# A transformer tower with a two-of-eight expert layer: another order of the work with other buffers and fewer small products, and expert results weighted in their steps and added to the output rows in memory

**Trace summary.** The page is one execution under the profiler, slowest core; times in us unless marked ns, Lnnn a source line. Parts: engine busy times, 40 slices in busy tenths (PEclk is TensorE's granted clock), DMA queues, the critical chain, the costliest instruction groups (busy, mean ns, idle before and its releaser), DMA issues.

```text
span 1228.0 us, 21058 instructions
## 1 busy us (share of the span) xinstructions
PE 1080.5 (88%) x7536; PEld 894.8 (73%) x7536; DVE 660.0 (54%) x2040; ACT 445.0 (36%) x892; POOL 270.6 (22%) x292
## 2 busy tenths in 40 slices
PE   5578899999999999999999998873799999999970
PEld 5466687787787787787787786752688888888860
DVE  2154677677677677677777777553122222222217
ACT  0233444445435434534534534320432323323220
POOL 2111023133133132232232121113022221222210
PEclk9688999999999899999999999885899999999995
DMA  9200000000000000000000000000241124111118
GB/s 310 89 7 7 1 8 14 8 21 11 11 21 11 11 21 4 17 21 2 20 20 1 14 14 1 13 14 25 75 130 45 50 86 131 45 45 46 49 51 293
DMA packets 37250, 54.16 MB, mean 44 GB/s; under 512 B 6354, under 2 KB 31252, under 8 KB 37172
## 3 DMA queue, kind: packets, MB, share of 16 engines
q1 hardware_dynamic: 21204, 22.35, 6.3%
q0 software_dynamic: 8160, 16.79, 4.2%
q10 hardware_dynamic: 7808, 13.98, 3.4%
HBM read 34.73 MB, written 18.37 MB: 43 GB/s over the span
## 4 chain that ended last, share of the span: by engine, by line
PE 73%; DVE 16%; DMA 3%; issue 3%; ACT 2%; SPq 1%; POOL 0%; DVEq 0%; ACTq 0%; POOLq 0%
PE ring L649 12%; PE ring L489 8%; PE ring L350 7%; PE ring L358 6%; PE heads L637 5%; PE heads L525 5%; DVE mb L1071 4%; PE heads L640 3%; PE heads L517 3%; PE ring L637 3%; PE ring L587 3%; PE ring L394 2%; PE ring L342 2%; PE ring L410 2%; PE ring L457 2%
## 5 line engine op out<-in xcount | busy, mean ns | idle before, releaser
L810 POOL TENSOR_TENSOR sm<-sm,const 128x2 f32<-128x2 f32 (+2 forms) x64 | 56.1, 877 | 533.6 <-DVE sm L938 334.7
L857 POOL DMA_INDIRECT expert_results<-y,goes_to x74 | 71.0, 959 | 263.0 <-DVE goes_to L1180 230.6
L1071 DVE TENSOR_REDUCE mb<-heads 128x4 f32<-128x1024 f32 x96 | 113.0, 1220 | 16.1 <-PE heads L517 16.1
L740 ACT ACTIVATE prob<-heads 128x1024 f32<-128x1024 f32 x96 | 93.0, 1021 | 39.6 <-PE heads L525 39.3
L489 PE MATMUL ring<-xT,w_qk 128*128 128x256 f32 x384 | 101.6, 419 | 1.1 <-ACT xT L668 1.1
L489 PEld LDWEIGHTS ring<-xT,w_qk 128*128 128x128 f32 x384 | 77.7, 210 | 26.2 <-issue 10.7
L1157 DVE COPY goes<-kq 128x4 f32<-128x4 f32 x38 | 6.5, 170 | 142.0 <-PE ring L621 142.0
L649 PE MATMUL ring<-early,prob 128*128 128x192 f32 x480 | 81.3, 326 | 0.0
L649 PEld LDWEIGHTS ring<-early,prob 128*128 128x128 f32 x480 | 77.5, 190 | 0.0
L649 PE MATMUL ring<-arena,prob 128*128 128x192 f32 x408 | 69.5, 326 | 1.1 <-ACT prob L770 1.1
L350 PE MATMUL ring<-xT,m_qk 128*128 128x256 f32 x256 | 65.0, 399 | 4.4 <-ACT xT L676 2.0
(11 more groups left out here) (237 smaller groups left out, 2258.1 us busy)
## 6 DMA issues: line engine op xcount, KB each, us to landing
kq<-expert_rows SPq DMA_DIRECT2D x38, 194.0 KB, 2.5
arena<-in_e_w ACTq DMA_DIRECT2D x8, 576.0 KB, 5.0
early<-expert_results ACTq DMA_DIRECT2D x8, 384.0 KB, 7.1
kq<-expert_results ACTq DMA_DIRECT2D x8, 384.0 KB, 7.1
arena<-in_e_w SPq DMA_DIRECT2D x4, 576.0 KB, 10.1
expert_rows<-idle SPq DMA_DIRECT2D x8, 194.0 KB, 9.5
expert_results<-y,goes_to POOLq DMA_INDIRECT x74, 2.3
kq<-in_e_w ACTq DMA_DIRECT2D x2, 576.0 KB, 4.1
```

The lines of the kernel that those rows point to most:

```text
L740: last = nc.scalar.activation(prob[:, 2 * pair:2 * pair + 2, :, :].rearrange("p i t n -> p (i t n)"), heads[:, 2 * pair:2 * pair + 2, :].r ...
L810: nc.gpsimd.tensor_tensor(x[:, at + width:at + 2 * width], x[:, at:at + width], K["power"][:, 0:width], ALU.pow).then_inc(pool_done, 1)
L857: nc.gpsimd.indirect_dma_start(out=dram_y, out_offset=bass.IndirectOffsetOnAxis(ap=goes_to[:, t_:t_ + 1], axis=0), in_=ey[:, t_ * D:(t_ + ...
L1071: last = nc.vector.tensor_reduce(mb[p][:].rearrange("p t (i x) -> p i t x", x=32)[:, 2 * pair:2 * pair + 2, :, HD], heads[:, 2 * pair:2 * ...
```

**Starting point.**

| | us |
|---|---|
| median of 3 runs | 1228.03 |
| lowest, highest | 1227.91, 1230.42 |
| profiled execution | 1229.76 |
| its span in the trace | 1228.0 |
| PE busy | 1080.5 (88%) |
| DVE busy | 660.0 (54%) |
| ACT busy | 445.0 (36%) |
| POOL busy | 270.6 (22%) |

**Task.**

```python
def _L0_tok_ref(...):      # per batch: embedding, one-head attention, feed forward
    y = emb[x] + pos_encoding(...)
    attn = softmax(einsum('bsh,bth->bst', y @ Wq + bq, y @ Wk + bk))
    y = layernorm2d(y + einsum('bst,bth->bsh', attn, y @ Wv + bv) @ Wo + bo, ln1_w, ln1_b)
    return layernorm2d(y + gelu((y @ W1 + b1) @ W2 + b2), ln2_w, ln2_b)
# _L0_attn_ref: the 16 best of the last 128 positions, the previous one and a phrase mean
def _L0_ffn_ref(...):      # 12-head attention, then the experts
    x = x + _attention(_layer_norm(x, ln1_g, ln1_b), qkv_w, qkv_b, proj_w, proj_b)
    xn = _layer_norm(x, ln2_g, ln2_b).reshape(B * N, C)
    top_logits, top_idx = top_k(xn @ gate_w, 2)
    top_gates = softmax(top_logits)
    y = gelu(einsum('td,edh->teh', xn, w1) + b1)      # 8 experts, 192 -> 768 -> 192
    return x + einsum('ted,te->td', einsum('teh,ehd->ted', y, w2) + b2, gates)
h = _L0_tok_ref(x, ...)
h = h + _L0_attn_ref(_layernorm(h), ...)
h = h + _L0_ffn_ref(_layernorm(h), ...)
```

**Modification.** Four things change. (1) The rounds are replaced by one sorted order for each engine: each task has a time within its batch, each batch a time at which it begins, and the waits for PSUM banks are derived from that order. The bank assignment is new, `xT` has three buffers in place of two, and the copy of `qk2` goes from DVE to ACT. (2) At the beginning `ids` and `const` are loaded first, the embedding gathers are issued ahead of the presets, only folds 0 and 1 come before the first task, and the wait for the idle rows moves to the first scatter. (3) Fewer small products: the phrase score takes two in place of four (POOL adds its two halves first), the ranks two in place of five. (4) A row carries its logit gap as a third extra column (`e` to the gap, from POOL); each step weights its results and adds them by an accumulating indirect DMA to the output, into which `base` has been stored batch by batch. The stage that read results back is gone, and the output has 256 further rows for idle slots.

```diff
-PE_BEAT = ["o2.3", "qk1.2", "qk2.2", "S0.2", "yT.0", "stat2.1", "proj.3", ...]
+START = (0.00, 1.18, 2.34, 3.52, 4.69, 5.86, 7.04, ..., 16.41, 17.59)
+PE_AT = {"yT": 0.057, "q1": 0.263, "v1": 0.606, "s1": 0.735, ..., "proj": 4.079, "x2T": 4.608, "logit": 5.046, "rank": 5.466}
...
+def steps(at):
+    return [(name, n) for _, n, name in sorted((START[n] + x, n, name) for name, x in at.items() for n in range(B))]
...
-        xT = two("xT", [P, 2, S])
+        xT = [sb(f"xT_{k}", [P, 2, S]) for k in range(3)]
...
         def _(sp):
+            sp.dma_start(ids[:], A["ids"]).then_inc(ids_loaded, 16)
+            sp.dma_start(const[:], A["const"]).then_inc(consts_loaded, 16)
             for k, dst, name in tower:
...
+            for n in range(B):
+                sp.wait_ge(pool_done, pool_count["base", n])
+                sp.dma_start(out[n * S:(n + 1) * S, :].rearrange("(t p) d -> p t d", p=P),
+                             base[n % 2][:].rearrange("p (t d) -> p t d", d=D)).then_inc(base_stored[n % 2], 16)
...
-            for k, (lhsT, rhs, n_chunks, width, _, _) in enumerate(folds):
...
-            pe.wait_ge(loaded, n_loaded)
-            pe.wait_ge(pool_preset, 1)
+            fold(0)
+            fold(1)
+            pe.wait_ge(consts_loaded, 16)
...
+            def bank(name, by, value):
+                if BANK[name] in emptied:
+                    pe.wait_ge(*emptied[BANK[name]])
+                emptied[BANK[name]] = (by, value)
...
                 for t in range(NT):
-                    for c in range(2):
-                        nc.tensor.matmul(ring[:, BANK["v2"], NT * D + t:NT * D + t + 1], pr[p][:, c, t * P:(t + 1) * P],
-                                         K["ones"][:, 0:1], start=(c == 0), stop=(c == 1))
+                    nc.tensor.matmul(ring[:, BANK["v2"], NT * D + t:NT * D + t + 1], pr[p][:, 0, t * P:(t + 1) * P],
+                                     K["ones"][:, 0:1], start=True, stop=True)
...
-                nc.tensor.matmul(r_[:, 0:NE], K["before"], cnt[p][:, 0, :], start=True, stop=True)
-                nc.tensor.matmul(r_[:, NE:2 * NE], K["before"], cnt[p][:, 1, :], start=True, stop=False)
-                nc.tensor.matmul(r_[:, NE:2 * NE], K["ones"], cnt[p][:, 0, :], start=False, stop=True)
-                nc.tensor.matmul(r_[:, 2 * NE:3 * NE], K["ones"], cnt[p][:, 0, :], start=True, stop=False)
-                nc.tensor.matmul(r_[:, 2 * NE:3 * NE], K["ones"], cnt[p][:, 1, :], start=False,
-                                 stop=True).then_inc(pe_done, 1)
+                nc.tensor.matmul(ring[:, BANK["rank"], 0:NE], K["before"], both_t[p][:], start=True, stop=True)
+                nc.tensor.matmul(ring[:, BANK["rank"], NE:2 * NE], K["ones"], both_t[p][:], start=True, stop=True).then_inc(pe_done, 1)
...
             def scatter(e, t, g):
...
                     nc.gpsimd.indirect_dma_start(
-                        out=dram_y, out_offset=bass.IndirectOffsetOnAxis(ap=goes_to[:, t_:t_ + 1], axis=0),
-                        in_=ey[:, t_ * D:(t_ + 1) * D], in_offset=None).then_inc(y_scattered, 16)
+                        out=out, out_offset=bass.IndirectOffsetOnAxis(ap=goes_to[:, t_:t_ + 1], axis=0),
+                        in_=ey[:, t_ * D:(t_ + 1) * D], in_offset=None, compute_op=ALU.add).then_inc(y_scattered, 16)
                 pool.wait_ge(y_scattered, g * 32 + 32)
...
-                nc.vector.scalar_tensor_tensor(goes_f[:], goes[:, :, 1], K["expert"][:, e:e + 1], goes[:, :, 0],
-                                               ALU.not_equal, ALU.add).then_inc(goes_done, 1)
+                nc.vector.scalar_tensor_tensor(weight[:, 0, :], goes[:, :, 1], K["expert"][:, e:e + 1], goes[:, :, 2],
+                                               ALU.is_equal, ALU.max)
+                nc.vector.tensor_copy(weight[:, 4, :], goes[:, :, 0])
+                link_g(nc.vector.tensor_scalar(weight[:, 1, :], goes[:, :, 2], 1.0, None, ALU.add), g, 1)
+                link_g(nc.vector.reciprocal(weight[:, 2, :], weight[:, 1, :]), g, 2)
+                nc.vector.tensor_tensor(weight[:, 3, :], weight[:, 0, :], weight[:, 2, :], ALU.mult).then_inc(v_chain, 1)
                 spread(g + 1)
                 dve.wait_ge(y_psum, g + 2)
                 dve.wait_ge(y_free, g + 1)
...
+                for t_ in range(NT):
+                    last = nc.vector.tensor_scalar(ey[:, t_ * D:(t_ + 1) * D], ey[:, t_ * D:(t_ + 1) * D],
+                                                   weight[:, 3, t_:t_ + 1], None, ALU.mult)
+                last.then_inc(y_ready, 1)
...
-            with dve.Fori(0, B // BACK) as n:   # and the loops of ACT and SP that go with it
-                ...
```

More of the change, by code:

```diff
@@ L44 @@
 CONSTS = {"ident": 128, "ones": 128, "mean": 128, "before": 128, "pos": 384, "mask": 384, "seq": 384,
[L45 to L55, removed]
@@ L62 @@
[L62 to L72, removed]
@@ L75, in counts @@
-def counts(beat):
-    return {step: k + 1 for k, step in enumerate(x for x in steps(beat) if x[0] not in ("gather", "place"))}
+          "phrase": 256, "real": 2, "expert": 8, "region": 8, "place": B * NT, "idle": NT, "power": 4, "euler": NT}
+START = (0.00, 1.18, 2.34, 3.52, 4.69, 5.86, 7.04, 8.21, 9.38, 10.56, 11.72, 12.89, 14.07, 15.24, 16.41, 17.59)
+PE_AT = {"yT": 0.057, "q1": 0.263, "v1": 0.606, "s1": 0.735, "p1T": 0.824, "a1": 0.884, "stat1": 0.982, "y1T": 1.080,
[4 rows of a table added]
+ACT_AT = {"yT": 0.069, "q1": 0.276, "v1": 0.674, "p1": 0.804, "p1T": 0.836, "y1T": 1.197, "gelu": 1.371, "hT": 2.047,
+          "ph": 2.089, "q2": 2.130, "v2": 2.222, "pv": 2.255, "e2": 2.308, "wT": 2.429, "xT": 2.715, "qk0": 2.756,
+          "v3": 2.872, "qk1": 2.968, "qk2": 2.979, "P0": 3.007, "oc0": 3.172, "P1": 3.386, "oc1": 3.701, "P2": 3.764,
+          "oc2": 3.880, "x2T": 4.692}
@@ new lines @@
+DVE_AT = {"s1": 0.768, "R1": 0.905, "st1": 1.013, "y1": 1.045, "R2": 1.545, "st2": 1.761, "y2": 1.900, "h": 1.987,
[3 rows of a table added]
+POOL_AT = {"y": 0.023, "gather": 0.253, "r1": 1.040, "r2": 1.777, "r3": 1.981, "phr": 2.171, "r4": 2.628, "r5": 4.237,
+           "base": 4.247, "place": 5.564}
+BANK = {"yT": 2, "q1": 2, "v1": 1, "s1": 0, "p1T": 0, "a1": 0, "stat1": 2, "y1T": 3, "f": 3, "stat2": 0, "hT": 2,
+        "ph": 1, "q2": 2, "q3": 3, "s2": 0, "v2": 2, "pv": 1, "wT": 1, "sum": 0, "xT": 1, "qk0": 0, "v3": 2, "qk1": 1,
+        "qk2": 0, "m0": 3, "o0": 1, "m1": 1, "o1": 0, "m2": 1, "o2": 0, "proj": 2, "x2T": 2, "logit": 3, "rank": 3}
@@ L80, in block_kernel, with counts @@
+def steps(at):
+    return [(name, n) for _, n, name in sorted((START[n] + x, n, name) for name, x in at.items() for n in range(B))]
+def counts(at):
+    return {step: k + 1 for k, step in enumerate(x for x in steps(at) if x[0] not in ("gather", "place"))}
 def block_kernel(nc, A, out):
@@ L130, in block_kernel @@
         e_affine = sb("e_affine", [P, 2, 2])
-        base = sb("base", [P, B, NT * D])
-        gates = sb("gates", [P, B, NT, 2])
+        base = two("base", [P, NT * D])
         logit_gap = sb("logit_gap", [P, B, NT])
@@ L163, in block_kernel @@
         lg = two("lg", [P, NT, NE])
-        cnt = two("cnt", [P, NT, NE])
+        cnt, both_t = two("cnt", [P, NT, NE]), two("both_t", [P, NE])
         pos_e = two("pos_e", [P, NT, NE])
@@ L181, in block_kernel @@
         eh = prob[:].rearrange("p i t n -> p (i t) n")
[L182 to L186, removed]
+        goes, weight = sb("goes", [P, NT, AT]), sb("weight", [P, 5, NT])
+        goes_to = sb("goes_to", [P, NT], u32)
         def small(s, at, n=1):
@@ L198, in block_kernel @@
         pe_done, act_done, dve_done, pool_done = sem("pe_done"), sem("act_done"), sem("dve_done"), sem("pool_done")
-        pe_count, act_count, dve_count, pool_count = (counts(x) for x in (PE_BEAT, ACT_BEAT, DVE_BEAT, POOL_BEAT))
+        pe_count, act_count, dve_count, pool_count = (counts(x) for x in (PE_AT, ACT_AT, DVE_AT, POOL_AT))
         gathered = [sem(f"gathered_{s}") for s in SLOTS]
@@ L208, in block_kernel @@
         v_chain, d_chain = sem("vector_chain"), sem("vector_links")
-        back_there, back_free, summed, final_stored, final_free = (
-            [sem(f"{x}_{k}") for k in range(BACK)] for x in ("back_there", "back_free", "summed", "final_stored", "final_free"))
-        gap_exp = sem("gap_exp")
+        base_stored = [sem(f"base_stored_{s}") for s in SLOTS]
         def each_step(eng, body, first=None):
@@ L228, in total_steps, with beats @@
                     + eng.value_load(steps_of[0:1, 2 * NE - 1:2 * NE], min_val=0, max_val=MAX_STEPS - 1))
[L230 to L236, removed]
+        def beats(at, chain):
+            chains, following = {}, {}
+            for name, n in steps(at):
+                if n not in chains:
+                    chains[n] = chain(n)
+                    following[n] = next(chains[n])
                 assert following[n] == name, (n, name, following[n])
-                following[n] = next(at[n], None)
```

(145 more changed lines are left out.)

185 lines of the change are left out of this document (87 added, 98 removed), and 7 rows, old and new, of tables (DVE_AT, PE_AT).

**Forecast.** TensorE was taken to bound both large stages, the rounds and the expert steps. Beginning, products and end summed to 1228 - 14 - 13 - 32 = 1169, taken as 1168 us, range 1143 to 1205 us.

**After the run.** Change in run time: -6.4%.

The changed kernel takes 1149.52 us (median of 4 runs, 1148.3 to 1151.76) against 1228.76 us before: a ratio of 0.9356, with an interval of 0.9337 to 0.9375. It is 79 us faster.

A forecast was written before the change was run, and what follows sets the result against it.

The forecast's parts named there:

- The order: Rounds: the new order has at most 7 us in 200 of idle to win, may cost at both ends: 0.
- Five fewer products a batch: Rounds: five products fewer per batch, 5 x 16 x 0.2 = 16 us, of which about 13 reach the end.
- The beginning: Start: both waits go, first task at about 18 us instead of 34.9, three folds come back later; net -14 us.
- The end: After the last scatter: all 34 us go, weighting and a slower landing give 2 us back; net -32.
- The steps: Expert steps: weighting off TensorE's path, loop 6.7 of 8.57 us, accumulating write free up to about 4.2 us landing, expected 3.5.
- the way to the other side: Expert steps: accumulating write lands after 6.5 us or more, 36 steps add 80 us, about 1248 us; slower: 0.06.

**Why the prediction was right in direction and too small in size.**

Main cause, as measured: of the 79 us (1228.76 to 1149.52 us), the order of the work in the rounds (the stretch in which the batches run through their tasks) with its bank assignment gives 26 us, the shorter end 26 us, the earlier beginning some 15 us, and the thinned products 12 to 15 us. The prediction had 1168 us, a gain of 60. It missed the first of these.

**The order, forecast at 0 us: wrong.** The step argued that PE was busy for 192.9 of 200 us in the steady part, so at most 7 us in 200 could be won. The busy share indeed did not rise. But busy time isn't work. The kernel before ran with a granted clock of 0.96 to 0.98 over 110 to 700 us, as the clock fell to the lower of its two levels (1.2 in place of 2.4 GHz) again and again, and in the new order it stayed at 1.00. The timeline of PE of the kernel before shows the same line in such a fall and one batch later:

```profile
328.52 1.99 PE L525 MATMUL heads<-kq 32*128 32x256 f32 x16 [0.27 <-DVE kq L1077]
```

```profile
375.67 1.15 PE L525 MATMUL heads<-kq 32*128 32x256 f32 x16 [0.27 <-DVE kq L1077]
```

The same 16 instructions take 1.99 against 1.15 us. PE is counted as busy in both. That the new rounds are the cause is shown by two kernels with the same products, beginning and end, both with as many small products as before: 1190.56 us with the rounds and banks of before, 1164.72 us in the new order, 25.8 us apart. The windows of the first lose 18.6 us to the clock from 110 to 700 us, those of the second none; so the clock is most of the 26 us. From 20 to 110 us, where the pipeline fills, the clock is at 0.94 in the new order and at 0.89 in the old; where it drains the new order gains nothing (0.86 against 0.88 in the last 105 us up to the last batch's `x2` transposes). Over the whole stretch PE is busy for 716.3 us in place of 739.8 us for the same products. Order, bank assignment and the engine that copies `qk2` were changed together in this comparison, so their shares stay open. The page "TensorE: Matmul & The Clock Gate" of the Trainium skill, in its section on HAM oscillation, describes a kernel whose clock falls with each pause of the engine. The trace agrees only in part. A pause does come just ahead: from 324.3 to 327.7 us PE was busy for 2.76 of 3.4 us, and from 327.9 to 331.4 us the clock was at 0.61. But one batch later the same instructions came with the same waits, busy for 2.77 of 3.4 us, and no fall followed, as the windows of this pause and of the stretch behind it show:

```profile
371.45:374.85 3.40, 2.77 (x33) 1.00 0.00 0
375.05:378.55 3.50, 3.23 (x28) 1.00 0.02 5
```

**Which feature of the order lets the clock fall is open.** The stretch ahead of a fall has the ranks' narrow products and two waits. With two products in place of five for the ranks in the old order the falls stayed (0.98, 0.98, 0.98, 0.97 and 0.97 from 200 to 700 us), so these products alone aren't it. Putting all narrow products back in the new order brought none. Nor is it the sum of the waits: from 150 to 650 us PE waits for 16.8 us on three lines in the old order and for over 21 us on nine lines in the new one, the longest single wait being 1.0 and 1.1 us. Waits of some other length at some other place were not tried, nor the banks alone.

**Five fewer products a batch, forecast at 13 us: about right.** Putting them back cost 15.2 us by the medians, 1161.9 - 1149.9 = 12.0 us by the spans. Each product is two matmul instructions in the trace (7536 and 7376 in the two kernels) and not the one pass of 0.25 us of the forecast's reading; the two overlap, and one of the ranks' products starts 0.22 us behind the one before, so the 0.2 us that it took was right all the same. The forecast also held only with the new order: in the old one, thinning the ranks alone (48 of the 80 products) gained 3.8 us, since PE then waited 0.66 us longer in each batch for VectorE's maxima.

**The beginning, forecast at -14 us net: right in size, by two errors that cancel.** The first task starts at 20.3 in place of 34.9 us. The forecast had it at 18 us and gave 3 us back for the three folds between the tasks. They gave nothing back: with the rounds of before in the new frame, first transposes to the last batch's `x2` transposes take 829.9 - 20.9 = 809.0 us, against 809.7 us with all folds ahead (the first also has a third buffer of `xT`). With the late constants and the wait for the idle rows put back, the kernel took 1167.27 in place of 1149.52 us.

**The end, forecast at -32 us: six too many.** The read-back stage is gone, as forecast. But from the start of the last product (1136.6 us) to the end of the span it takes 13.3 us, and the prediction had 5 + 2 = 7. After the last product the results are weighted, the first issue starts at 1138.94 us and the second at 1140.80 us, each of 1.55 us; its rows land 3.5 us after its start, at about 1144.3 us, and for 5.6 us more until the end of the span at 1149.9 us no engine works and no transfer runs:

```profile
1144.00:1146.00 2.00, 0.00 (x0) 0.00 (x0) 0.00 (x0) 0.00 (x0) 0.00 (x0) 0.50 0.00 0
```

Up to the landing it takes 1144.3 - 1136.6 = 7.7 us, about what was forecast; the term that failed is the rest, which the forecast put at nothing. What it consists of stays open. It isn't a fixed time behind a landing: with a plain write in place of the accumulating one the last issue starts at 1135.44 us and lands 2.3 us later, and then 9.4 us pass until the end of the span.

**The steps, forecast unchanged: right, and the way to the other side did not come.** That way was a landing of 6.5 us or more, which would have set each step at 10.8 us. The accumulating write lands after 3.5 us in the median (forecast: 3.5) and 6.2 us at most, against 2.3 us for a plain one, and the steps took 313.8 in place of 312.9 us. With a plain write, which leaves out the addition, the kernel took 1148.92 us in one run. The loop of one step: the results from 1008.16 us, the weighting, the second issue at 1012.16 us and 3.5 us to land make 7.5 us, less than the 8.58 us of a step. The forecast came to 6.7 us before the slower landing, but counted the landing from the end of the issue instead of its start. In nine steps between 860 and 1130 us the landing was the last thing that the results waited for, and not even these slowed TensorE, which was busy for 313.8 of 314.1 us from 822.8 to 1136.9 us:

```profile
DVE y L1206 <- PE ring L655: 65.2, 23, 2.9
DVE y L1206 <- POOLq L876: 31.9, 9, 4.3
```

**What to carry to other kernels.**

Read the clock beside the busy share before calling an engine full: a busy share of 96% at a clock of 0.97 hides time that another order of the same instructions gives back. A removed instruction is worth its time only if no wait stands behind it that takes the time up; look at the next wait on that engine. Place a new helper task in an engine's list by what stands behind it, not by how short it is: in the old order, with the 0.7 us addition ahead of gathers, scatters and a power on GpSimd (and with the copy of `qk2` on ScalarE), the kernel took 1327.08 us, and GpSimd was seen to stand idle for 10.17 us ahead of that addition while all of these waited.

**What the runs showed of the hardware that was not expected.**

- The accumulating indirect DMA holds GpSimd for 1.55 us an issue, the plain one for 0.96 us, with the same rows. In one stretch of 18 us its queue had 576 packets at 22.1% of the engines' time, against 192 packets at 6.5% for the plain write and the same 0.39 MB:

```profile
q0 software_dynamic: 576, 0.39, 22.1%
```

```profile
q0 software_dynamic: 192, 0.39, 6.5%
```

The page "Collectives: The Full Stack" of the Trainium skill, in its section on the bandwidth ceiling, says of the add in a ReduceScatter that it needs two source reads. This trace agrees only in that more goes through the queue for the same bytes: it counts three packets for one, and no run here shows what each of them does.

- A fall of the clock recurred about every second batch in the kernels with the old order, though each batch repeats the same instructions: in the kernel before a batch takes 375.67 - 328.52 = 47.15 us, and the falls from 230 to 610 us come at about 236, 328, 420, 516 and 608 us. One pass of the same stretch lowered the clock and the next did not.
